# The weights' adjacency buffer goes out in five transfers per flush

## Chip, cores and metric

One core of one Trainium2 chip runs the whole kernel in one launch. The metric is the device time of that execution in microseconds, as a median of several runs. The engines are TensorE (PE in the profile; PEld its weight loads), VectorE (DVE), ScalarE (ACT), GpSimd (POOL) and SyncE (SP), which here only issues transfers; sixteen DMA engines move the data of all queues.

## What is computed

A graph of 3125 nodes with 128 features and 100000 edges, sorted by destination, passes through four residual graph layers. Cut to what matters:

```python
h = relu(layernorm(x)); x = x + L0(h)   # per relation r (8): segment_sum(h[src]*w, dst) @ W[r]
h = relu(layernorm(x)); x = x + L1(h)   # h + alpha * (segment_sum(h[src]*w, dst)/deg @ W.T + b)
h = relu(layernorm(x)); x = x + L2(h)   # two relational layers, 10 relations, mean per relation
h = relu(layernorm(x)); x = x + L3(h)   # mean(h[src]) @ W_rel.T + b + h @ W_root.T, rows normalised
```

L0 and L1 use the same sources, destinations and edge weights `w`. So does the kernel: while it gathers for L0, it also writes down the weighted adjacency matrix, and L1 is then a dense product with that matrix.

## The kernel before

The edges stand in 784 tiles of 128 edges (one per partition), two tiles are a **group** (392 of them), eight groups a **ring** (49), and two rings a **block** of work that belongs to 128 destination nodes (25 blocks; pass 0 finishes 23 of them in its loop). There are five passes: 0 (L0), 1 (L1, dense), 2 and 3 (the two relational layers of L2), and a last one for L3, which is folded into pass 3.

In **pass 0** every engine runs through the groups in the order of the program, and they meet at semaphores:

- GpSimd gathers the 128 source rows of each tile from `tables[0]` in DRAM into the buffer `msg` (`gather`, L530, `work<-node_table,stage` in the profile). `msg` has room for one ring, eight groups. The indices of a pair of groups come from ScalarE (`act_stage_pair`, L682), which copies them into `stage` as soon as TensorE is done with the group eight places earlier (`seg_done`).
- VectorE builds two one-hot matrices per tile (`dve_build`, L1319 and L1337), three groups ahead (`LAG`), and adds TensorE's sums into a window of destination nodes (L1353). Once a block it takes a finished block out of that window, clears it, and combines products (L606, L609 and others).
- ScalarE builds a third one-hot (`act_build`, L657, L667).
- TensorE (`pe_group`) multiplies the gathered rows with the one-hots (L938, L945) and two one-hots with each other (L962), which gives a strip of the adjacency matrix: 25 source blocks x 14 destinations. L967 carries over the first column from the group before. Once a block come the products with the layer's weights (L999).
- ScalarE places that strip in `abuf` (`act_place`, L675), a buffer in SBUF of [128 partitions, 25 source blocks, 2 halves, 96 destinations]. One ring fills one half (`parity`), the next ring the other. Each placement adds 1 to the semaphore `placed`, which begins at `BANKS` = 2.
- SyncE writes a filled half to `adj` in DRAM (`sp_flush_ring`, L406): the **flush**. It waits for the eight placements of the ring (L403), and for the flush before (`flushed`, since neighbouring flushes overlap in `adj`). A DMA adds 16 to its semaphore when it has landed. Before ScalarE places the first strip of a ring, it waits for the flush of the ring two before, which was in the same half (`ring_turns`).

A flush is 128 x 25 = 3200 lines of 96 numbers, 384 B each, 1200 KB. From ring 38 on SyncE also loads, between two flushes, the first chunk of `adj` back into SBUF in five pieces (`sp_load_chunk`, L443), for the dense pass. After the last flush it loads that pass's weights (L377). Passes 2 and 3 gather in the same way and have no flush.

Of the kernel before, what the change touches and what calls it, by code (L numbers as in the profile page):

```python
# [27 lines left out]
RING = 8  # L28
OHRING = 4
BANKS = 2  # L30
# [3 lines left out]
BODY = 16  # L34
HEAD = 24
SLOTS = 4
RW = SLOTS * P + WIN
CAP = 96
# [17 lines left out]
FIN = 24  # L56
TAKEN_BY_ACT = [3]
EXTRA = 8
RELS = [R0, 1, R2, R2, 1]
WEIGHTED = [True, True, False, False, False]  # L60
GATHER = {0: 0, 2: 1, 3: 2}
# [7 lines left out]
def graph_layers(nc, x_in, src_in, dst_in, base_in, type8_in, logit_in, w_in, comp_in, bases_in,  # L69
# [5 lines left out]
    ITER = NG // RING  # L75
    NB = -(-N // P)
# [3 lines left out]
    PIECES = NB // PIECE  # L80
# [4 lines left out]
    EARLY_CHUNK = STEP * RING * 2 * (NB - 2 - PIECES) - LATE >= CHUNK  # L85
# [11 lines left out]
    adj = nc.dram_tensor("adjacency_weights", [P, NB, ND], F32).ap()  # L97

    ctx = ExitStack()
    with ctx:  # L100
        def sb(name, shape, dt=F32):
            return ctx.enter_context(nc.sbuf_tensor(name, shape, dt))

        def sem(name):
            return ctx.enter_context(nc.semaphore(name))
# [4 lines left out]
        src = sb("src", [P, NT + RING * GT], I32)  # L110
        weight = sb("weight", [P, NT + EXTRA])
        local = sb("local", [P, NT + EXTRA])
        key = sb("key", [P, NT + EXTRA])
        type10 = sb("type10", [P, NT + EXTRA])
        stage = sb("stage", [P, RING // PAIR, PAIR * GT], I32)
# [51 lines left out]
        def carve(n, dt=F32):  # L167
            a = agg[:, col[0]:col[0] + n]
            col[0] += n
            assert col[0] <= AGG  # L170
            return a if dt == F32 else a.bitcast(dt)

        def slots(t, n):
            return t.rearrange("p (s n) -> p s n", n=n)
# [4 lines left out]
        ring = slots(ring_w, RW)  # L179
        neglo = carve(NT + EXTRA)  # L180
        akey = carve(NT + EXTRA)
        ckey = carve(NG + EXTRA)
# [9 lines left out]
        abuf = abuf_w.rearrange("p (b s n) -> p b s n", s=2, n=CAP)  # L192
# [48 lines left out]
        def by_relation(n):  # L241
            return agg[:, 0:n * N].rearrange("p (r n) -> p r n", n=N)
# [34 lines left out]
        act_go, dve_go, sp_go = sem("act_go"), sem("dve_go"), sem("sp_go")  # L277
# [4 lines left out]
        placed = sem("placed")  # L282
        flushed = sem("flushed")
# [59 lines left out]
        ROUNDS, before = [], 0  # L343
        for k, relations in [(0, 1)] + list(enumerate(RELS)):
            for first in range(0, relations, at_most):
# [5 lines left out]
        def ring_place(b):  # L351
            at = (b % SLOTS) * P
            return at if isinstance(b, int) else nc.s_assert_within(at, 0, (SLOTS - 1) * P)
# [17 lines left out]
        def load_weights(sp, k):  # L371
# [3 lines left out]
                                   (w3rel_in, w3root_in, b3_in)][k]  # L375
            n = RELS[k]
            sp.dma_start(wts[:, 0:n, :], w_src.rearrange("(r d) f -> d r f", d=F)).then_inc(wload[k], 16)  # L377
# [21 lines left out]
        def sp_flush_ring(sp, r, parity):  # L399

            base = sp.value_load(base_row[0:1, bass.ds(RING * r, 1)], min_val=0, max_val=N - 1)
            sp.wait_ge(placed, RING * r + (BANKS + RING))
            sp.sem_inc(sp_go, 1)  # L403
            sp.wait_ge(flushed, 16 * r)
            sp.sem_inc(sp_go, 1)
            sp.dma_start(adj[:, :, bass.ds(base, CAP)], abuf[:, :, parity, :]).then_inc(flushed, 16)  # L406

        def sp_store_block(sp, k, b):

# [5 lines left out]
        def sp_pass0(sp):  # L415
            for r in range(HEAD // RING):
                sp_flush_ring(sp, r, r % 2)

            def body(j):
                sp_flush_ring(sp, 2 * j + 3, 1)  # L420
                sp_flush_ring(sp, 2 * j + 4, 0)

            early = PIECES if EARLY_CHUNK else 0
            with sp.Fori(0, NB - 2 - early) as j:
                body(j)
            for j in range(NB - 2 - early, NB - 2):

                sp_load_chunk(sp, 0, True, [j - (NB - 2 - early)])
                body(j)

        def sp_pass2(sp):
            with sp.Fori(0, NFULL) as b:
                sp_store_block(sp, 2, b)
            sp_store_block(sp, 2, NFULL)

        def sp_load_chunk(sp, c, first, which=range(PIECES)):

            w = CHUNK if not isinstance(c, int) else min(CHUNK, N - c * CHUNK)
            for p in which:
                if not first:  # L440
                    sp.wait_ge(piece_used, c * PIECES + (p + 1 - PIECES))
                    sp.sem_inc(sp_go, 1)
                sp.dma_start(pieces[:, p, :, 0:w],  # L443
                             adj[:, p * PIECE:(p + 1) * PIECE, bass.ds(c * CHUNK, w)]
                             ).then_inc(piece_loaded[p], 16)

        def sp_dense_pass(sp, k):

            if NFC > 1:
                sp_load_chunk(sp, 1, False)  # L450
                with sp.Fori(1, NFC - 1) as c:
                    sp_load_chunk(sp, c + 1, False)
                    for i in range(SLOTS):
                        sp_store_block(sp, k, SLOTS * c + (i - SLOTS))
            sp_load_chunk(sp, NFC, False)
            for b in range(SLOTS * max(NFC - 2, 0), NB):
                sp_store_block(sp, k, b)

        def sp_last_weights(sp):

            sp.wait_ge(adj_done, OHRING + 2 * NG)
            sp.wait_ge(a_ready, 2 * (NG + LAG))
            sp.wait_ge(lo_ready, 2 * (NG + LAG))
            sp.dma_start(w4, w3rel_in).then_inc(wload[4], 16)
            sp.dma_start(root4, w3root_in).then_inc(wload[4], 16)
            sp.dma_start(bias4, b3_in.partition_broadcast(P)).then_inc(wload[4], 16)
# [12 lines left out]
        def sp_weights(sp, k):  # L479

            sp.wait_ge(prod_done, k * NB + 1)
            sp.wait_ge(comb_done, k * NB + 1)
            load_weights(sp, k)

        def sp_fast(sp):
            sp.wait_ge(fast_ready, 1)
            sp_pass0(sp)

            sp.wait_ge(flushed, 16 * ITER)
            if not EARLY_CHUNK:  # L490
                sp_load_chunk(sp, 0, True)
            sp_weights(sp, 1)
            sp_dense_pass(sp, 1)
            sp_weights(sp, 2)
            sp_pass2(sp)
            sp_weights(sp, 3)
            sp_last_weights(sp)
            sp_leave(sp)
# [94 lines left out]
        def take(engine, k, b):  # L593

            n, q = RELS[k] + (k in COUNTS), GATHER[k] * NB
            slot = ring[:, 0:n, bass.ds(ring_place(b), P)]
# [155 lines left out]
        def act_pass02(act, k):  # L752
            for g in range(LAG):
                act_build(act, k, g, g)
            if k == 2:

                act.wait_ge(stored, 16 * NB * (k - 1))

            def ring_turns(g, parity, flushes, places, b=None, first_turn=0):
                for u in range(RING):  # L760
                    if b is not None:
                        act_finish(act, k, b, first_turn + u)
                    act_build(act, k, g + u + LAG, u + LAG)
                    if u == 0 and flushes is not None:

                        act.wait_ge(flushed, flushes)
                    act_place(act, k, g + u, u, parity, places[u])
                    if u % PAIR == PAIR - 1:
                        act_stage_pair(act, k, g + u, u // PAIR)

            def load(g, n):
                row, top = (place_row, CAP - WIN) if k == 0 else (base_row, N)
                return loads(row, g, n, mybir.EngineType.Activation, top)

            for r in range(HEAD // RING):
                ring_turns(RING * r, r % 2, 16 * (r - 1) if r >= 2 and k == 0 else None, load(RING * r, RING))
            with act.Fori(0, NB - 2) as j:
                ring_turns(BODY * j + HEAD, 1, 32 * j + 32 if k == 0 else None,
                           load(BODY * j + HEAD, RING), j, 0)
                ring_turns(BODY * j + (HEAD + RING), 0, 32 * j + 48 if k == 0 else None,  # L780
                           load(BODY * j + (HEAD + RING), RING), j, RING)
            for b in range(NB - 2, NB):
                for u in range(BODY):
                    act_finish(act, k, b, u)
# [143 lines left out]
        def pe_group(pe, k, g, u, ring_no, parity, carry):  # L928

            gi, n = GATHER[k], RELS[k] * WIN  # L930
            ps = bank[u % BANKS]
# [260 lines left out]
        def pe_transform(pe, k):  # L1192
            aggs = by_relation(RELS[k])
            pe.wait_ge(agg_ready, k + 1)
            if k == 1:
                pe.wait_ge(wload[k], 16 * 2)
            for b in range(NB):
                m, n0 = rows(b), b * P
                if RELS[k] == R2:

# [703 lines left out]
```

## Time and profile before

| | us |
|---|---|
| three runs, median (lowest to highest) | 3438.66 (3431.58 to 3450.05) |
| the profiled execution, its time | 3445.07 |
| its span, first to last instruction | 3443.2 |
| pass 0, first to last flush issue | 105.2 to 1182.8 |
| POOL, PE, DVE, ACT busy | 2295.7, 2473.3, 2091.9, 1559.1 |

The profile is one execution. An engine counts as busy while it runs an instruction; waiting at a semaphore is idle time, and the trace puts it down to what came last ("<-"; "issue" is time without a wait that the profile shows). A gather counts on POOL only while GpSimd issues it; the rows arrive later. PEclk is the share of TensorE's full clock that was granted. The DMA share is the time of all packets over that of 16 engines; packets' times can overlap, so it can pass 1.

### The profile page before, as it was taken

Reading aid. Unit: us, or ns where it says so; the run is one execution under the profiler, and the core shown is the slowest. Engines: PE = TensorE matmul, PEld = TensorE weight load, DVE = VectorE, ACT = ScalarE, POOL = GpSimd, SP = SyncE. Lnnn points to the kernel's source line nnn. Section 1 sums busy time; section 2 is a strip of 40 time slices with the busy share of each in tenths; the row PEclk is TensorE's granted clock in tenths of the full one; section 3 lists DMA queues with packets and bytes.
Section 4 is the critical chain, followed back from the end, with each engine's and each line's share of the span. In section 5 each row is a group of like instructions: output and inputs, shape, how many; then the busy total and the mean of one; then the engine's idle time right before and its main releaser. Section 6 shows DMA issues by size and latency. Waiting matters only on the chain.

```text
span 3443.2 us, 69247 instructions
## 1 busy us (share of the span) xinstructions
PE 2473.3 (72%) x11594; PEld 1753.7 (51%) x11641; DVE 2091.9 (61%) x7308; ACT 1559.1 (45%) x4317; POOL 2295.7 (67%) x2379
## 2 busy tenths in 40 slices
PE   0888888898888997766666666665666666666566
PEld 0666666666666644545445444443444444444443
DVE  7766766676666624566666666665355555555556
ACT  1555655565555413666666666662122222222221
POOL 4676776777766402777777777774777777777770
PEclk9999999999999997677766777776577777777775
DMA  3678777777788883222222222211222212212121
GB/s 120 88 107 103 103 105 101 105 106 99 105 127 124 126 294 115 54 54 54 54 54 54 54 55 54 54 53 47 53 53 53 53 53 52 53 52 53 53 53 24
DMA packets 276078, 272.87 MB, mean 79 GB/s; under 512 B 200662, under 2 KB 217568, under 8 KB 275680
## 3 DMA queue, kind: packets, MB, share of 16 engines
q1 hardware_dynamic: 200544, 116.23, 21.0%
q0 software_dynamic: 75264, 154.29, 20.2%
q14 instruction: 254, 2.08, 0.2%
q8 instruction: 16, 0.26, 0.0%
HBM read 203.75 MB, written 66.61 MB: 79 GB/s over the span
## 4 chain that ended last, share of the span: by engine, by line
POOL 28%; issue 22%; PE 21%; DMA 18%; DVE 5%; ACT 2%; DVEq 1%; ACTq 1%; POOLq 0%; SPq 0%; PEldq 0%
POOL work L530 28%; DMA work<-node_table,stage 18%; PE bank L962 6%; PE bank L938 5%; PE bank L1139 4%; PE bank L1003 2%; PE bank L999 1%; DVE agg L1406 1%; ACT stage L682 1%; PE bank L1066 1%; DVE agg L606 1%; DVEq L646 1%; PE bank L967 1%; ACTq L646 0%; PE bank L945 0%
## 5 line engine op out<-in xcount | busy, mean ns | idle before, releaser
L530 POOL DMA_INDIRECT work<-node_table,stage x2352 | 2284.8, 971 | 1066.6 <-issue 831.2
L938 PE MATMUL bank<-work 128*128 128x140 f32 (+1 forms) x4704 | 1171.8, 369 | 759.9 <-DMA work<-node_table,stage 372.2
L938 PEld LDWEIGHTS bank<-work 128*128 128x128 f32 x4704 | 851.6, 239 | 1031.1 <-issue 457.6
L962 PE MATMUL bank<-agg 128*128 128x350 f32 (+1 forms) x2352 | 839.3, 470 | 0.0
L1321 DVE TENSOR_SCALAR work<-iota,key 128x140 f32<-128x140 f32 x1580 | 409.3, 300 | 354.3 <-issue 267.3
L675 ACT ACTIVATE agg<-bank 128x350 f32 x784 | 372.2, 475 | 552.0 <-PE bank L967 323.3
L657 ACT ACTIVATE agg<-iota,agg 128x128 f32<-128x128 f32 x1580 | 540.4, 391 | 169.8 <-issue 129.5
L1353 DVE TENSOR_TENSOR agg<-agg,bank 128x140 f32 (+1 forms) x1176 | 336.1, 286 | 430.9 <-PE bank L938 376.8
L962 PEld LDWEIGHTS bank<-agg 128*128 128x128 f32 (+1 forms) x2352 | 375.5, 173 | 122.6 <-issue 9.5
L667 ACT ACTIVATE agg<-agg,cols 128x256 f32<-128x256 f32 (+1 forms) x790 | 401.6, 508 | 29.5
L682 ACT ACTIVATE stage<-src 128x4 int32 (+1 forms) x588 | 115.4, 196 | 652.8 <-PE bank L938 652.8
L1337 DVE TENSOR_SCALAR agg<-iota,agg,weight 128x350 f32<-128x350 f32 x790 | 342.7, 476 | 86.6 <-PE bank L967 76.1
L1319 DVE TENSOR_SCALAR work<-iota,key,weight 128x112 f32<-128x112 f32 x790 | 239.0, 356 | 194.6 <-issue 183.1
L1340 DVE TENSOR_SCALAR agg<-iota_h,agg 128x350 bf16<-128x350 f16 x790 | 234.3, 338 | 0.0
L1406 DVE SCALAR_TENSOR_TENSOR agg<-bank,inv,agg 128x128 f32<-128x128 f32 (+1 forms) x500 | 175.3, 351 | 75.2 <-DVE agg L1406 11.6
L967 PEld LDWEIGHTS bank<-agg,ident 128*128 128x128 f32 x782 | 147.9, 194 | 103.5 <-issue 34.4
L1003 PE MATMUL bank<-wts,agg 128*128 128x128 f32 (+1 forms) x1000 | 154.3, 323 | 5.1 <-DVE agg L1377 5.1
L1066 PE MATMUL bank<-agg 128*128 128x512 bf16 (+1 forms) x458 | 146.0, 434 | 15.4 <-DVE hb L1451 9.2
L1003 PEld LDWEIGHTS bank<-wts,agg 128*128 128x128 f32 (+1 forms) x1000 | 147.3, 231 | 7.4 <-issue 5.9
L1139 PE MATMUL bank<-agg,hb 128*128 128x512 f32 (+3 forms) x350 | 143.5, 558 | 6.1 <-ACT agg L838 6.1
L967 PE MATMUL bank<-agg,ident 128*128 x782 | 123.6, 246 | 1.9 <-ACT agg L675 0.8
L703 ACT ACTIVATE cols<-f_mv,cols 128x1 f32<-128x1 f32 (+1 forms) x75 | 22.0, 294 | 224.4 <-DVE f_mv L1420 173.0
(167 smaller groups left out, 1499.4 us busy)
## 6 DMA issues: line engine op xcount, KB each, us to landing
adjacency_weights<-agg SPq DMA_DIRECT2D x49, 1200.0 KB
agg<-adjacency_weights SPq DMA_DIRECT2D x30, 1280.0 KB, 6.2
work<-node_table,stage POOLq DMA_INDIRECT x2352
agg<-in_logits SPq DMA_DIRECT2D x1, 3920.0 KB, 15.1
node_table<-work SPq DMA_DIRECT2D x48, 64.0 KB
out<-x SPq DMA_DIRECT2D x6, 256.0 KB
node_table<-hb SPq DMA_DIRECT2D x4, 320.0 KB
agg<-adjacency_weights SPq DMA_DIRECT2D x5, 132.5 KB, 2.5
```

Source lines behind the costliest of these rows:

```text
L530: return pool.indirect_dma_start(dst, None, table, bass.IndirectOffsetOnAxis(ap=index, axis=0))
L657: act.activation(dist[:, j, :], iota[:, 0:P], ACT.Abs, bias=neglo[:, bass.ds(GT * g + j, 1)]).then_inc(dist_ready, 1)
L667: act.activation(lo, dist[:, :, :], ACT.Relu, bias=ones, scale=-1.0).then_inc(lo_ready, 1)
L675: act.activation(to, bank[2 + u % BANKS][:, 0:NB * WIN].rearrange("p (b n) -> p b n", n=WIN), ACT.Copy).then_inc(placed, 1)
L938: last = pe.matmul(ps[:, 0:n], msg[:, s, :], oh[:, s % (OHRING * GT), 0:n], start=(j == 0), stop=(j == GT - 1))
L962: last = pe.matmul(pa, lo, a, start=(j == 0), stop=(j == GT - 1 and carry is None))
L967: last = pe.matmul(first, ident[:, :], abuf[:, :, before, bass.ds(carry, 1)], start=False, stop=True)
L1003: last = pe.matmul(bank[5 + r // 4][0:m, (r % 4) * F:(r % 4 + 1) * F], S[:, r, 0:m], wts[:, r, :], start=True, stop=True)
L1139: last = pe.matmul(bank[0][:, 0:w], hb[0:m, a, :], pieces[0:m, p, i, 0:w], start=(a == 0), stop=(a == NB - 1))
L1321: last = dve.tensor_scalar(o, iota[:, 0:n], key[:, c], None, ALU.is_equal)
L1337: last = dve.tensor_scalar(a_oh_w[:, s, :], iota[:, 0:NB * WIN], akey[:, c], weight[:, c], ALU.is_equal, ALU.mult)
L1353: dve.tensor_tensor(win, win, ps[:, 0:slices * WIN].rearrange("p (r n) -> p r n", n=WIN), ALU.add).then_inc(acc_done, 1)
```

## The change

`sp_flush_ring` makes five transfers of five source blocks each (128 x 5 lines of 384 B, 240 KB). The first goes out when the ring's eight groups are placed and the flush before has landed, as before; each further one when one more group of the next ring is placed. The last ring of the pass has no next one, and its five go out together. A flush now adds 5 x 16 to `flushed`, and all waits on it are scaled. The lines on `early` make no difference here, since `EARLY_CHUNK` is true.

```diff
+FLUSHES = 5
...
             base = sp.value_load(base_row[0:1, bass.ds(RING * r, 1)], min_val=0, max_val=N - 1)
-            sp.wait_ge(placed, RING * r + (BANKS + RING))
-            sp.sem_inc(sp_go, 1)
-            sp.wait_ge(flushed, 16 * r)
-            sp.sem_inc(sp_go, 1)
-            sp.dma_start(adj[:, :, bass.ds(base, CAP)], abuf[:, :, parity, :]).then_inc(flushed, 16)
+            paced = not (isinstance(r, int) and r == ITER - 1)
+            for p in range(FLUSHES):
+                if p == 0 or paced:
+
+                    sp.wait_ge(placed, RING * r + (BANKS + RING + p))
+                    sp.sem_inc(sp_go, 1)
+                if p == 0:
+                    sp.wait_ge(flushed, 16 * FLUSHES * r)
+                    sp.sem_inc(sp_go, 1)
+                hi = slice(p * NB // FLUSHES, (p + 1) * NB // FLUSHES)
+                sp.dma_start(adj[:, hi, bass.ds(base, CAP)], abuf[:, hi, parity, :]).then_inc(flushed, 16)
...
-            sp.wait_ge(flushed, 16 * ITER)
+            sp.wait_ge(flushed, 16 * FLUSHES * ITER)
...
-                ring_turns(RING * r, r % 2, 16 * (r - 1) if r >= 2 and k == 0 else None, load(RING * r, RING))
+                ring_turns(RING * r, r % 2, 16 * FLUSHES * (r - 1) if r >= 2 and k == 0 else None, load(RING * r, RING))
...
-                ring_turns(BODY * j + HEAD, 1, 32 * j + 32 if k == 0 else None,
+                ring_turns(BODY * j + HEAD, 1, 32 * FLUSHES * j + 32 * FLUSHES if k == 0 else None,
...
-                ring_turns(BODY * j + (HEAD + RING), 0, 32 * j + 48 if k == 0 else None,
+                ring_turns(BODY * j + (HEAD + RING), 0, 32 * FLUSHES * j + 48 * FLUSHES if k == 0 else None,
```

SyncE's queue before, one flush inside the loop of pass 0 (`agg` is the big buffer that holds `abuf`; the brackets name the semaphores that a row waits for):

```order
L401 TENSOR_LOAD base_row
L401 ISA x2
L402 REGISTER_ALU
L404 REGISTER_ALU [waits placed]
L406 REGISTER_ALU [waits flushed]
L406 DMA adjacency_weights<-agg 3200x1x96
```

And in the changed kernel, the first three of the five transfers (two more of the same three rows follow):

```order
L402 TENSOR_LOAD base_row
L402 ISA x2
L407 REGISTER_ALU
L410 REGISTER_ALU [waits placed]
L413 REGISTER_ALU [waits flushed]
L413 DMA adjacency_weights<-agg 128x5x96
L407 REGISTER_ALU
L413 ISA [waits placed]
L413 DMA adjacency_weights<-agg 128x5x96
L407 REGISTER_ALU
L413 ISA [waits placed]
L413 DMA adjacency_weights<-agg 128x5x96
```

One transfer of 3200 lines has become five of 640, and each of the four new ones has a wait for a placement of its own in front of it.

SyncE's queue at the end of the pass, the last flush and what stands behind it, before:

```order
L406 REGISTER_ALU [waits placed,flushed]
L406 DMA adjacency_weights<-agg 3200x1x96
L377 DMA wts<-in_w1t 128x128 [waits comb_done,prod_done,flushed]
L380 DMA bias<-in_b 128x128
L443 DMA agg<-adjacency_weights 128x5x512 [waits piece_used] x5
```

And now:

```order
L413 REGISTER_ALU [waits placed,flushed]
L413 DMA adjacency_weights<-agg 128x5x96
L413 ISA
L413 DMA adjacency_weights<-agg 128x5x96
L413 ISA
L413 DMA adjacency_weights<-agg 128x5x96
L413 ISA
L413 DMA adjacency_weights<-agg 128x5x96
L413 ISA
L413 DMA adjacency_weights<-agg 128x5x96
L378 DMA wts<-in_w1t 128x128 [waits comb_done,prod_done,flushed]
L381 DMA bias<-in_b 128x128
```

Here the five have no waits between them. On the other engines no instruction has moved.

## Rows read from the trace of the kernel before

**Rows 1.** Stretches: length, busy time by engine, granted clock, DMA share, GB/s.

```profile
core 0: us, PE busy (x) PEld busy (x) DVE busy (x) ACT busy (x) POOL busy (x), PEclk, DMA share, GB/s
105.00:1183.00 1078.00, 945.29 (x4996) 685.88 (x4995) 735.17 (x2391) 625.06 (x1774) 746.37 (x758) 0.97 0.80 108
1400.00:2350.00 950.00, 634.72 (x3132) 467.21 (x3133) 599.78 (x2298) 608.35 (x1744) 723.26 (x744) 0.72 0.20 54
2400.00:3360.00 960.00, 608.02 (x2551) 439.28 (x2595) 521.17 (x1851) 217.62 (x512) 725.63 (x770) 0.73 0.20 53
```

**Rows 2.** POOL's gathers and waits, 105 to 1183, then waits of passes 2, 3.

```profile
L530 POOL DMA_INDIRECT work<-node_table,stage x758 | 746.4, 985 | 318.6 <-issue 215.4 <-ACT stage L682 103.1
POOL work L530 <- issue: 215.4, 690, 1.5
POOL work L530 <- ACT stage L682: 103.1, 68, 5.5
...
POOL work L530 <- ACT stage L682: 24.4, 80, 0.3
...
POOL work L530 <- ACT stage L682: 24.7, 81, 0.3
```

**Rows 3.** Chain that ended last, pass 0: start us, us, what.

```profile
218.04 13.62 DMA work<-node_table,stage
...
1138.18 17.45 DMA work<-node_table,stage
```

**Rows 4.** The flush's line over the span, and two issues in SyncE's timeline.

```profile
L406 SPq DMA_DIRECT2D adjacency_weights<-agg x49: 566/572/664, 105.2 to 1182.8; - x49
...
216.59 0.62 SPq L406 DMA_DIRECT2D adjacency_weights<-agg  x1
...
527.90 0.59 SPq L406 DMA_DIRECT2D adjacency_weights<-agg  x1
```

**Rows 5.** The same chain in pass 2.

```profile
1942.65 2.51 DMA work<-node_table,stage
```

**Rows 6.** Stretches behind the flush of 527.90, columns as in rows 1.

```profile
528.00:532.00 4.00, 3.95 (x21) 2.59 (x21) 3.60 (x14) 2.14 (x7) 3.02 (x3) 1.00 0.70 164
532.00:542.00 10.00, 7.26 (x41) 5.31 (x41) 5.86 (x19) 7.40 (x21) 7.70 (x8) 1.00 1.22 112
542.00:544.00 2.00, 2.00 (x8) 1.27 (x9) 0.97 (x3) 0.00 (x0) 1.39 (x3) 0.79 0.43 121
544.00:546.00 2.00, 2.00 (x10) 1.65 (x9) 0.98 (x3) 1.18 (x5) 0.77 (x1) 0.50 0.24 66
```

**Rows 7.** TensorE's timeline, groups' first matmuls: start, us, line [idle before <-releaser].

```profile
505.33 0.69 PE L938 MATMUL bank<-work 128*128 128x112 f32 x4 [1.05 <-issue]
...
513.75 0.67 PE L938 MATMUL bank<-work 128*128 128x112 f32 x4 [1.61 <-issue]
...
527.37 0.69 PE L938 MATMUL bank<-work 128*128 128x112 f32 x4 [0.54 <-issue]
...
536.90 0.67 PE L938 MATMUL bank<-work 128*128 128x112 f32 x4 [0.41 <-issue]
...
539.05 0.45 PE L938 MATMUL bank<-work 128*128 128x112 f32 x2
541.83 0.47 PE L938 MATMUL bank<-work 128*128 128x112 f32 x2 [2.33 <-DMA work<-node_table,stage]
...
550.92 0.69 PE L938 MATMUL bank<-work 128*128 128x112 f32 x4 [1.09 <-issue]
```

**Rows 8.** Timelines at the pass's end: the last gather, TensorE's last group.

```profile
1168.84 1.05 POOL L530 DMA_INDIRECT work<-node_table,stage  x1 [0.30 <-issue]
...
1181.52 0.30 PE L967 MATMUL bank<-agg,ident 128*128 x2
```

**Rows 9.** SyncE's waits (us, times, longest), and the page's shortest load.

```profile
SPq L403 <- ACT agg L675: 982.6, 49, 26.7
...
agg<-adjacency_weights SPq DMA_DIRECT2D x5, 132.5 KB, 2.5
```

**Rows 10.** TensorE's waits for gathers, 1400 to 2350 us.

```profile
PE bank L938 <- DMA work<-node_table,stage: 122.0, 203, 1.6
```

More of the change, by code:

```diff
@@ L421, in body @@
                 sp_flush_ring(sp, 2 * j + 4, 0)
-            early = PIECES if EARLY_CHUNK else 0
+            early = PIECES if EARLY_CHUNK else 1
             with sp.Fori(0, NB - 2 - early) as j:
@@ L426, in sp_pass0 @@
             for j in range(NB - 2 - early, NB - 2):
-                sp_load_chunk(sp, 0, True, [j - (NB - 2 - early)])
+                if EARLY_CHUNK:
+                    sp_load_chunk(sp, 0, True, [j - (NB - 2 - early)])
                 body(j)
```

## Prediction

> **What bounds the kernel now.** I read the table of stretches first, because the change touches one of them only. Flushes go out in pass 0 alone, from 105 to 1183 us, and there the DMA engines are busy 0.80 of the time; in passes 2 and 3, where the same gathers run without flushes, it is 0.20 [rows 1]. So the question is what pass 0 waits for.
>
> Next, who paces it. GpSimd issues all gathers, 32 per block of two rings. In pass 0 one takes 985 ns, and the ordinary gap in front of the next is 215.4 / 690 = 0.31 us; in 68 places the gap is instead a wait for ScalarE's stage copy, 103.1 us together [rows 2]. In passes 2 and 3 the gathers come every 950/744 = 1.28 us and 960/770 = 1.25 us [rows 1], and their stage waits are ordinary gaps (24.4 us in 80, 24.7 in 81) [rows 2]. So in pass 0 GpSimd is stopped by something that the other passes don't have: 103.1 - 68 x 0.31 = **82 us**.
>
> The stage copy waits for the group eight places earlier, so TensorE must have been late. The chain of waits shows why: a gather that GpSimd starts at 218.04 lands 13.62 us later [rows 3], and the flush had gone out 1.45 us before it, at 216.59 [rows 4]. The longest such piece is 17.45 us, and the seven longest pieces of the chain in this pass are all gathers in flight; in pass 2 one lands in 2.51 us [rows 3, 5]. The stretches behind the flush of 527.90 say how it goes: 164 GB/s in the first 4 us, then 112 GB/s for 10 us with a DMA share of 1.22 (the packets' times overlap), and 0.43 and 0.24 from 542 on [rows 4, 6]. A flush thus occupies the engines for some 14 us of the 22.45 us that a ring takes (48 rings from the first issue, at 105.2, to the last, at 1182.8 [rows 4]). TensorE lives on groups that landed before, then stops for 2.33 us in the middle of a group at 541.83 [rows 7], and its granted clock falls to 0.50 (1.2 GHz) in the stretch 544 to 546 [rows 6]. GpSimd, whose slots come free only as TensorE finishes groups, stops behind it.
>
> **What the change does to each part.**
>
> *The blackout.* A piece is 240 KB. In the first 4 us the engines moved 164 x 4 = 656 KB, gathers included, before they slowed [rows 6]; so a piece alone should be past them in about 2 us, and the next one goes out only when a further group is placed, 2.15 us (TensorE from stock, 536.90 to 539.05 [rows 7]) to 2.6 us later. A gather then waits for one piece, not for five: an estimate of 2.5 us [rows 5] plus up to 3, against 13.62. Eight groups of slots at GpSimd's pace are 8 x 2 x 1.3 = 21 us, which such a delay does not use up. So the stage waits should go.
>
> *What then limits.* GpSimd without them: 1078 - 82 = 996 us for 758 gathers, 1.314 us each, 21.0 us a ring, **42.0 us a block**. TensorE and VectorE together: from 505.33 to 539.05 TensorE starts 13 groups and does one block's products without waiting for a DMA, 33.7 us (four of these starts stand in rows 7; that of 539.05 is the 14th); three more groups are 3 x 2.15 = 6.5, and the 1.09 us in front of 550.92 comes once a block [rows 7]: **41.3 us a block**. Before, a block is 2 x 22.45 = 44.9. The two limits lie close, so they will disturb each other now and then; I add 0.4 us to the larger: 42.4. Over 24 blocks that gains 24 x 2.5 = **60 us**. The bounds are 0 (blackout as before) and 82 us (every stage wait gone); I take a value nearer to the upper one, since the first 4 us of a flush [rows 6] are the nearest row to a lone piece.
>
> *The end of the pass.* The last gather is issued at 1168.84, and TensorE's last group ends at 1181.52 + 0.30 [rows 8]: it is late by several groups. If the last gather lands in 2.5 us and two groups are left then (2 x 2.15), the pass ends 7 us after that issue, against 13 now. I take **5 us**, between 0 and 6.
>
> *What is added.* Four more issues per flush, 196 in all, about 0.57 us each at the length of the old one [rows 4], and four waits on placed groups, on a queue that stands 982.6 us waiting for placed groups anyway [rows 9]. Behind SP's waits stand only the next flush and, from ring 38 on, the five loads of the first chunk, which TensorE reads behind the pass's last group and products. The last flush is unpaced: some 4 x 0.57 = 2.3 us later, beside TensorE's own work on that chunk. I cost all this at nothing; with its cover gone it is the 2.3 us. ScalarE waits for a flush where it starts the ring after next in the same buffer. The last piece goes out when four groups of the next ring are placed, so four groups, 10.5 us at 21.0 a ring, are left for it to land. A 132.5 KB load lands in 2.5 us [rows 9]: covered, at nothing.
>
> *The sum.* 60 + 5 = 65 us. The profiled execution takes 3445.07 us, span 3443.2; 3445.1 - 65 = 3380. The median of the runs, 3438.66, is 6.4 us below the profiled one, so the forecast is **3374 us** (3345 to 3405 with the bounds and the spread of the runs).
>
> **A rule against it.** A gather that was issued just behind the flush landed 13.62 us later, about when the flush was over [rows 3, 4]. The Trainium skill, "DMA: Bandwidth & Descriptors", section "Queues, rings and completion order", says instead that each engine takes its queues in turn, packet by packet. By that rule gathers would never have waited for a whole flush, there would be no blackout to break up, and the sum would be 0; the trace disagrees. The same page's rules for kernel authors want transfers joined to 1 MiB or more, with about 2 us fixed for each: by that the five pieces cost 8 us more per flush, which is the second rival's mechanism.
>
> **The rivals.**
>
> *The flush queue never runs empty.* After the first 4 us the engines move 112 GB/s [rows 6]; 240 KB are then 2.2 us, what a group takes. If the engines turn to gathers only when the flush queue is empty, five pieces that follow each other at 2.2 us are one flush of 14 us again. For it: the gather of 218.04 was left out almost from the flush's start [rows 3, 4]. Against it: a flush is fast for 4 us, and TensorE without gathers places nothing, so the pieces would wait too. Gain 0 to 15 us: 3424 to 3439. Chance 0.17. (Without any gain this is also the time by the skill's rule on turns.)
>
> *Pieces in a row, slower than before.* If each piece pays its own landing before the next moves, five pieces take 14 + 4 x 2.5 = 24 us [rows 5, 6] from the flush's issue. It decides once the flush passes 21 us, the time until ScalarE needs that buffer again: then the flush becomes the bound, 24 us a ring against 22.45, 48 x 1.55 = 74 us: 3513; at 23 us it would be 3465. For it: once the first 4 us are over, a flush moves no more than 112 GB/s with its gathers. Against it: nothing but placed groups holds a piece back. Chance 0.08.
>
> *TensorE's clock.* Once GpSimd paces the pass, TensorE waits a little for nearly every group. In pass 2 it does so 203 times and is granted 0.72; in pass 0 it is 0.97 [rows 1, 10]. Of the 41.3 us of a block, 1.61 + 0.54 + 0.41 + 1.09 = 3.65 us are idle [rows 7] and 37.65 work; granted 0.93 the work would take 40.5, the block 44.1, and 24 x 0.8 = 19 us would be left to gain: about 3419. Against it: a TensorE that falls behind finds its gathers landed and stops waiting. Chance 0.05.
>
> **How the numbers follow.** Forecast 0.70, the rivals 0.17, 0.08 and 0.05. The range reaches from 3345 up into the first rival, to 3432: it holds nearly all of the forecast, the clock's case and over half of the first rival, about 0.8. What a measurement can tell from no change is 0.5%, 17 us, so faster means below 3421.5: the forecast, the clock's case for the most part, a little of the first rival: 0.76. Within 0.5%: 0.15. Slower: 0.09.
>
> **What would show it.** In the profile after: the stage waits of GpSimd in pass 0 fall from 103.1 us in 68 to ordinary gaps; the chain's longest gather pieces are below 8 us; the time from first to last flush falls from 1077.6 to about 1015 us; passes 2 and 3 keep their time. It is wrong if gathers still land 13 us after a flush's first piece (first rival), or if ScalarE's copies into the buffer wait for the flush (second).

## Result and profile after

The changed kernel takes 3402.38 us (median of four runs, 3397.37 to 3414.79), the kernel before 3435.12 beside it (four runs, 3429.35 to 3450.05): ratio 0.9916, interval 0.9894 to 0.9938. It is faster, as forecast, but by 33 us and not by 65: half of the gain is missing. (A ratio is estimated from the single executions and need not be the quotient of the two medians, here 0.9905; by the ratio the gain is 29 us.) Ratios leave out an execution that took over 1.5% more than its kernel's fastest; there was one, the profiled execution of run e4 below (3544.27 us). On a second chip the ratio is 0.997 (0.9958 to 0.9983), on a third 0.9908 (0.9877 to 0.9939). The changed kernel takes 3401 to 3404 us on all three; it is the kernel before that differs, 3411.5 to 3439.1.

The profiled execution after took 3414.79 us, span 3413.0, so 30.2 us less span. Lines of the shared code stand 8 further down: L530 is L538, L938 is L946, L1319 is L1327, L682 is L690; the flush's L406 is L413. First the table of stretches of the changed kernel, with those three that answer to [rows 1]:

```profile
105.00:1155.00 1050.00, 938.28 (x5002) 685.33 (x5002) 737.09 (x2391) 624.98 (x1774) 748.06 (x758) 0.97 0.58 111
1372.00:2322.00 950.00, 616.10 (x3131) 451.15 (x3129) 600.98 (x2298) 606.71 (x1744) 723.34 (x744) 0.75 0.20 54
2372.00:3332.00 960.00, 617.73 (x2595) 444.58 (x2595) 520.91 (x1849) 217.84 (x513) 725.95 (x769) 0.73 0.20 53
```

The same 758 gathers of pass 0 now fit in 1050 us instead of 1078; passes 2 and 3 issue what they did (744 and 769 gathers). The flush's line over the span, in the changed kernel:

```profile
L413 SPq DMA_DIRECT2D adjacency_weights<-agg x245: 372/372/456, 104.8 to 1154.7; - x123
```

First to last issue takes 1049.9 us, against 1077.6 before [rows 4] and the 1015 that the prediction named. At the pass's end GpSimd's last gather and TensorE's last group read so in the changed kernel's timelines:

```profile
1138.79 1.04 POOL L538 DMA_INDIRECT work<-node_table,stage  x1 [0.30 <-issue]
...
1151.02 0.30 PE L975 MATMUL bank<-agg,ident 128*128 x2
```

The last gather comes 30.05 us earlier than in [rows 8] and the last group 30.50 us earlier: all of the gain is made inside pass 0, before its last gather. Behind that gather stand 12.53 us, where 12.98 stood. The waits in pass 0 of the changed kernel (us in all, times, longest):

```profile
DVE work L1327 <- issue: 120.2, 68, 4.9
PE bank L946 <- issue: 108.4, 114, 5.8
DVE work L1327 <- PE bank L953: 81.1, 28, 5.2
POOL work L538 <- ACT stage L690: 71.1, 59, 5.6
```

There is no wait of TensorE for a gather any more. GpSimd still stops for ScalarE's stage 71.1 us in 59, though; it was 103.1 in 68 [rows 2]. And in the chain that ended last, the longest piece of a gather in flight is now near the end of pass 3:

```profile
3332.85 4.03 DMA work<-node_table,stage
```

No piece of 13 or 17 us [rows 3] is left. So the lateness of the gathers went as forecast, and something else keeps TensorE, and through it ScalarE and GpSimd, waiting. Two timelines show where. VectorE at the start of a block (where its loop turns), in the kernel before as it was profiled again on the third chip:

```profile
547.59 0.27 DVE L1353 TENSOR_TENSOR agg<-agg,bank 128x126 f32 x1
552.37 0.58 DVE L1319 TENSOR_SCALAR work<-iota,key,weight 128x112 f32<-128x112 f32 x2 [4.52 <-issue]
```

The same place in the changed kernel:

```profile
539.20 0.27 DVE L1361 TENSOR_TENSOR agg<-agg,bank 128x126 f32 x1
544.50 0.58 DVE L1327 TENSOR_SCALAR work<-iota,key,weight 128x112 f32<-128x112 f32 x2 [5.03 <-PE bank L953]
545.71 1.05 DVE L1345 TENSOR_SCALAR agg<-iota,agg,weight 128x350 f32<-128x350 f32 x2 [0.63 <-issue]
```

VectorE stands 5.03 us where it stood 4.52, and 0.63 more a little later. (The trace puts the first down to TensorE; by the program, what VectorE waits for there is the group whose sums it had added just before, at 539.20.) TensorE's groups there, in the changed kernel:

```profile
541.39 0.69 PE L946 MATMUL bank<-work 128*128 128x112 f32 x4 [1.09 <-issue]
543.57 0.68 PE L946 MATMUL bank<-work 128*128 128x112 f32 x4
547.05 0.67 PE L946 MATMUL bank<-work 128*128 128x112 f32 x4 [1.03 <-issue]
551.06 0.67 PE L946 MATMUL bank<-work 128*128 128x112 f32 x4 [1.70 <-issue]
```

Its sums go to two banks in turn, so the third group of the block (547.05) can't start before VectorE has added the first. Right behind that its granted clock falls, in the same kernel's table of stretches:

```profile
552.70:556.10 3.40, 3.40 (x12) 2.46 (x11) 2.03 (x8) 1.67 (x5) 2.07 (x3) 0.50 0.49 109
```

That is 1.2 GHz for 3.4 us (1.00 in the 11.5 us before).

### The profile page after: what moved, and what is told of

It is laid out like the page before. It is cut to its first block, busy times and chain, and to the rows that moved or that the text cites. A ratio compares the mean times of both kernels' runs of the same rounds, so it can differ in the third digit from the quotient of the medians.

```text
span 3413.0 us, 70217 instructions
## 1 busy us (share of the span) xinstructions
PE 2457.0 (72%) x11640; PEld 1743.4 (51%) x11641; DVE 2094.2 (61%) x7308; ACT 1557.6 (46%) x4317; POOL 2298.0 (67%) x2379
## 4 chain that ended last, share of the span: by engine, by line
PE 35%; POOL 25%; issue 21%; DMA 8%; DVE 6%; ACT 2%; DVEq 1%; ACTq 1%; POOLq 0%; SPq 0%; PEldq 0%
POOL work L538 25%; PE bank L970 15%; PE bank L946 9%; DMA work<-node_table,stage 8%; PE bank L1147 4%; PE bank L1011 2%; PE bank L975 2%; PE bank L1007 1%; PE bank L953 1%; DVE agg L614 1%; PE bank L1074 1%; DVE agg L1414 1%; ACT stage L690 1%; DVE work L1327 0%; DVEq L654 0%
## 5 line engine op out<-in xcount | busy, mean ns | idle before, releaser
L538 POOL DMA_INDIRECT work<-node_table,stage x2352 | 2287.1, 972 | 1035.0 <-issue 835.5
L946 PE MATMUL bank<-work 128*128 128x140 f32 (+1 forms) x4704 | 1154.7, 365 | 754.7 <-DMA work<-node_table,stage 328.1
L946 PEld LDWEIGHTS bank<-work 128*128 128x128 f32 x4704 | 840.0, 236 | 1020.7 <-issue 462.9
L970 PE MATMUL bank<-agg 128*128 128x350 f32 (+1 forms) x2352 | 826.0, 464 | 0.0
L690 ACT ACTIVATE stage<-src 128x4 int32 (+1 forms) x588 | 115.4, 196 | 649.1 <-PE bank L946 647.6
L1327 DVE TENSOR_SCALAR work<-iota,key,weight 128x112 f32<-128x112 f32 x790 | 240.9, 358 | 206.6 <-issue 121.4
L975 PEld LDWEIGHTS bank<-agg,ident 128*128 128x128 f32 x782 | 148.9, 195 | 101.7 <-issue 32.9
L1074 PE MATMUL bank<-agg 128*128 128x512 bf16 (+1 forms) x504 | 160.6, 440 | 10.6 <-DVE hb L1459 10.6
L975 PE MATMUL bank<-agg,ident 128*128 x782 | 124.6, 247 | 0.8
```

The costliest lines, as they stand in the source:

```text
L538: return pool.indirect_dma_start(dst, None, table, bass.IndirectOffsetOnAxis(ap=index, axis=0))
L946: last = pe.matmul(ps[:, 0:n], msg[:, s, :], oh[:, s % (OHRING * GT), 0:n], start=(j == 0), stop=(j == GT - 1))
L970: last = pe.matmul(pa, lo, a, start=(j == 0), stop=(j == GT - 1 and carry is None))
L975: last = pe.matmul(first, ident[:, :], abuf[:, :, before, bass.ds(carry, 1)], start=False, stop=True)
```

## Experiments

Two theories came first. **V**: the pass is now bound by VectorE and TensorE, which take longer for a block than I had reckoned, whatever the flush does. **G**: the flush's traffic still slows the gathers. A third, **F**, grew out of the first four runs. Medians are given with their ratio to the kernel before on the same chip; the experiments, e1 to e15, ran on several chips.

**No flush at all** (e1; the change with the transfer replaced by its signal; the dense pass reads other data, by a second edit not shown, since adjacency never reaches DRAM):

```diff
-                sp.dma_start(adj[:, hi, bass.ds(base, CAP)], abuf[:, hi, parity, :]).then_inc(flushed, 16)
+                sp.sem_inc(flushed, 16)
```

> The changed kernel without the flush's transfers: SyncE adds to the semaphore instead, nothing is written to the adjacency tensor, and the loads of the dense pass read the same number of bytes from the logits. Theory V (in the changed kernel TensorE and VectorE set the pace of pass 0 around the block boundary, at 44.2 us a block; what lateness of gathers is left costs nothing): 3395 to 3405 us, GpSimd's stage waits in pass 0 stay near 70 us. Rival G (gathers that still land in 4.0 us on the mean and 8.8 at most, against 2.5, are what holds GpSimd back): the stage waits vanish and about 50 us go, 3345 to 3360.

3375.91 us, ratio 0.9868 (0.9844 to 0.9892). Waits from 105 to 1100 us:

```profile
PE bank L946 <- issue: 87.7, 96, 5.6
POOL work L538 <- ACT stage L690: 29.0, 58, 5.3
```

Between the two theories' times, with stage waits that are nearly ordinary gaps, as G said. The flush still costs the changed kernel 25 to 28 us (3401.12 and 3404.30 on other chips, below), though TensorE never waits for a gather.

**Pieces without pacing** (e2; `paced = False`: the five go out in a row):

> The changed kernel with the five transfers of a flush issued one behind the other, without the waits on further groups. Theory B (a gather waits for every byte of the flush that was queued before it, so the pacing does it): gathers land up to 13 us late again, and the time is that of the kernel before, 3428 to 3442 us. Rival S (the engines change over to the gathers between two transfers, so the split alone does it): 3397 to 3410 us, longest gathers about 8 us.

3400.17 us, ratio 0.994 (0.992 to 0.9961): as good as the change elsewhere (3401 to 3404; it did not run on this chip). Averaged over the trace's landings a gather of pass 0 takes 6.4 us here, near the 7.1 before and far from the 4.0 of the change, and the longest 15.5, not the 8 of theory S: S had the time right, B the lateness. But TensorE waits for gathers only this much (105 to 1100 us):

```profile
PE bank L946 <- DMA work<-node_table,stage: 4.6, 6, 1.7
```

Lateness costs only what goes beyond TensorE's stock of landed groups. So the five-fold split gives the gain; the pacing adds little.

**ScalarE takes the finished block from VectorE**, in the change (e3) and in the kernel before (e4):

```diff
-TAKEN_BY_ACT = [3]
+TAKEN_BY_ACT = [0, 3]
```

> The changed kernel with ScalarE instead of VectorE taking the finished block out of the ring in pass 0 (TAKEN_BY_ACT = [0, 3]: a copy of 1.34 us and a clearing of 0.83 us per block move). Theory V: VectorE was the late one at the block boundary, so TensorE's stall of 1.70 us and the drop of its clock behind it go, 1.7 to 3.3 us a block over 23 blocks: 3330 to 3365 us. Rival G (late gathers are the bound): no change, 3395 to 3408.

> The same edit on the kernel before, with its flush in one transfer. Theory V with the blackout as a bound of its own in the kernel before: TensorE stands still for the flush in any case, and VectorE catches up there, so little is gained, 0 to 20 us: 3415 to 3438. If the two costs simply add: as much as in the changed kernel, 40 us or more, 3395 or below.

3389.35 us for the change so edited (0.9911; 0.9885 to 0.9936), 3521.36 for the kernel before so edited (3490.58 to 3544.27; ratio 1.0262; 1.0192 to 1.0332). Relieving VectorE of 2.2 us a block helps little, against V, and makes the kernel before some 80 us slower than either expectation allowed. In the second, whose profiled run took 3544.27 us, VectorE stands for up to 10 us without a wait that the profile shows:

```profile
DVE agg L1337 <- issue: 75.0, 16, 10.1
```

That is a large part of the 14 us for which a whole flush holds the engines [rows 6]. This led to **theory F**: at a loop's edge an engine must fetch instructions, in 8 KB packets of queue q14, over the same DMA engines as the flush. A flush starts when a ring is placed, and every second ring ends with a block, 2 us behind VectorE's last addition. The changed kernel's trace has four such packets around each edge (in the kernel before, the fourth comes 13 to 19 us behind the addition); the third starts 3.40 us after that addition in the kernel before (average of 21 blocks), 3.26 without a flush, 4.05 in the changed kernel. In the kernel before it starts ahead of the flush's first packet at 10 of these 21 edges, and some 0.1 us behind it on the mean; in the changed kernel at none, and 0.94 us behind. In e4 it lands 4.5 to 14.3 us behind the addition, and the second one-hot of VectorE's turn (L1337) follows it by 1.5 to 4.2 us at every edge (correlation of the two times 0.99 over 22 edges). A packet does not name its engine, so F needed tests.

**Pieces moved away from the edge**, for the flushes at a block's start (parity 0, e5), and, as the control, for those in mid-block (parity 1, e6), beside the change itself (e8); the edit of e5, with `parity == 1` in e6:

```diff
+PIECE_AT = [2, 2, 3, 3, 4]
...
-                    sp.wait_ge(placed, RING * r + (BANKS + RING + p))
+                    at = PIECE_AT[p] if paced and parity == 0 else p
+                    sp.wait_ge(placed, RING * r + (BANKS + RING + at))
```

> The five pieces of the flushes that begin at a block boundary (parity 0) start when groups 2, 2, 3, 3 and 4 of the next ring are placed, instead of 0 to 4; the other flushes stay as in the change. Theory F (in the change the flush's first pieces meet the instruction fetches that TensorE and VectorE make at their loops' edges, VectorE comes back later, and TensorE, with two PSUM banks, stands and loses its clock): the first pieces now come after the edge, VectorE's gap at the edge falls from 4.9 to about 4.4 us, TensorE's waits behind it by 1.0 to 1.4 us in each of 23 blocks, so the time is 20 to 35 us under the change's, 3365 to 3385 us, and fewer of the clock's drops than the change's 18. Theory C (the flush's traffic costs the same wherever in the ring it lies): the change's time within 8 us, 3394 to 3410 us.

> The same delay for the other half of the flushes alone, those that begin in the middle of a block (parity 1), where no engine is at its loop's edge. Theory F: nothing is moved away from an instruction fetch, so the time is the change's within 8 us, 3394 to 3410 us, and VectorE's gap stays at 4.9 us. A theory that the later start helps by itself (the gathers get a head start on each flush): 10 to 18 us less, half of what a delay of all flushes would give, and as much as the delay at the block boundaries gives.

> The change itself, unaltered, on the chip of these three runs, so that their differences can be read against it without the difference between chips: 0.9916 of the kernel before, within 0.002.

On one chip: late at the block 3382.35 us, the change 3401.12, late in mid-block 3459.31 (kernel before 3411.54; ratios 0.9915, 0.997 and 1.0145, with intervals of at most 0.0024 to either side). The first gains **18.8 us**, just under the 20 to 35 that F asked, and its gap at the edge falls to 4.53 us, from 4.70. (The two profiled executions differ by only 5.8 us, since that of the change was its fastest, and the clock falls 8 times in the loop in both, not less often as F had said.) The control was expected unchanged and lost 58 us, and its trace says why: its pieces come later, so the flush's tail now reaches into the block's edge. From 4 to 1 us before the end of VectorE's last addition of a block the flush takes 0.78 to 1.10 of the 16 engines there (by the microsecond, averages of 21 blocks), and 0.00 to 0.17 in the change on that chip. VectorE's return at the same kind of place, late at the block:

```profile
531.21 0.58 DVE L1329 TENSOR_SCALAR work<-iota,key,weight 128x112 f32<-128x112 f32 x2 [4.43 <-issue]
```

and late in mid-block:

```profile
559.91 0.59 DVE L1329 TENSOR_SCALAR work<-iota,key,weight 128x112 f32<-128x112 f32 x2 [6.41 <-issue]
```

Traffic taken from the edge shortens the stand, traffic brought to it lengthens it. That a later flush helps by itself falls with the control.

**VectorE without an edge**: its loop over the blocks of pass 0 written out, in the change (on two chips, e7 and e14) and in the kernel before (on two, e9 and e15).

```diff
-            with dve.Fori(int(k == 3), NB - 2) as j:
-                turns(BODY * j + HEAD, BODY, j)
+            if k == 0:
+                for j in range(NB - 2):
+                    turns(BODY * j + HEAD, BODY, j)
+            else:
+                with dve.Fori(int(k == 3), NB - 2) as j:
+                    turns(BODY * j + HEAD, BODY, j)
```

> The change, with VectorE's loop over the blocks of pass 0 written out, so that VectorE meets no loop edge between blocks in this pass. Theory F: the 4.9 us gap of VectorE and TensorE's stalls behind it (1.1 us at the third group of a block, and about half of 1.9 at the fourth) go, and with them the clock's drop; then GpSimd's 42 us a block is the bound: 3355 to 3380 us. Rival: VectorE's instructions must still be fetched, now all along the block and through every piece of the flush, and each late fetch stops it: the change's time or more, 3395 to 3450 us.

3363.53 us, ratio 0.9861 (0.9837 to 0.9885), 37.6 under the change on that chip, as F said. The instruction queue of the changed kernel, on its page:

```profile
q14 instruction: 256, 2.10, 0.2%
```

and with VectorE written out:

```profile
q14 instruction: 175, 1.43, 0.1%
```

81 packets fewer: the 23 blocks of pass 0 took 118 and now take 36. So most of the packets there are VectorE's.

> The kernel before, whole flushes, with VectorE's loop over the blocks of pass 0 written out. Theory F (the change is worth what was forecast where VectorE has no loop edge for the pieces to fall upon): the gathers held behind the whole flush still stop TensorE near the end of each ring by 2 to 2.6 us a block, while the edge is gone, so this kernel is 30 to 60 us slower than the change with VectorE written out, ratio to before 0.990 to 1.005, and the waits of TensorE for gathers (40 us in the profile of before) are all there. Rival (the pieces gain little even then, the whole flush's lateness having slack of its own): within 10 us of the change with VectorE written out, ratio 0.984 to 0.989.

The kernel before, so edited: 3403.20 us, ratio 0.9947 (0.9928 to 0.9966), 37 to 40 over the change so edited, but on other chips. So the four corners were run on one (e12 to e15):

> The kernel before, unaltered, profiled on the chip of the next three, so that the four make a table of two by two: whole flush or pieces, VectorE looped or written out. Theory F: block of pass 0 between 43.5 and 45 us in its profile, its waits at the end of the ring those of the first profile (TensorE for gathers about 40 us in the pass), so that the gain of the change on this chip lies in these waits, and what it gives back in the group after VectorE's edge. Rival (the gain differs between chips because the whole flush does not hold the gathers so long on some): TensorE's waits for gathers here under 20 us.

> The change. No waits of TensorE for gathers, VectorE's gap at its edge 4.7 to 4.9 us against 4.4 to 4.5 in the kernel before, and 15 to 35 us under the kernel before, 0.990 to 0.996.

> The change with VectorE written out in pass 0: 30 to 45 us under the change (what its edge costs beside the pieces), and 25 to 40 us under the next kernel (what the pieces are worth where VectorE has no edge).

> The kernel before with VectorE written out in pass 0: 10 to 25 us under the kernel before. If the edge cost both kernels alike (so that the pieces gave nothing back there), it would be 30 to 45 us under, as much as the change gains by it, and the pieces would be worth the same in both rows of the table.

```
median us (ratio to before)    VectorE looped     VectorE written out    gained by writing out
whole flush                    3437.58 (0.9988)   3418.89 (0.9951)       18.7
five pieces                    3404.30 (0.9908)   3365.88 (0.9795)       38.4
gained by the pieces           33.3               53.0
```

Each ratio's interval is 0.0021 to 0.0031 to either side, 7 to 11 us; by the ratios the pieces are worth 54 and 28 us. The pieces are worth **53 us where VectorE has no edge and 33 where it has one** (more than the 25 to 40 expected without an edge); 20 us are given back at the edge. That is about what moving the pieces won back (18.8, on another chip). The parts, averaged from the starts of TensorE's groups over 21 blocks of each trace:

```
                               VectorE's   TensorE's step to the group            block
                               gap, us     3rd   4th   5th   6th   7th   15th  16th   us
whole, looped (e12)            4.47        2.60  3.91  2.46  4.55  2.39  3.32  2.55   44.10
pieces, looped (e13)           4.76        3.02  3.98  3.02  4.63  2.18  2.16  2.16   43.43
whole, written out (e15)       1.22        2.44  2.16  2.75  4.46  3.10  3.44  2.67   43.40
pieces, written out (e14)      1.24        2.49  2.16  2.76  4.27  2.18  2.24  2.47   41.46
pieces late at block (e5)      4.53        2.40  3.97  2.61  4.56  2.18  2.16  2.16   42.31
pieces late in mid-block (e6)  6.58        4.72  4.01  3.05  4.41  2.18  2.16  2.16   45.55
```

First two rows: the pieces win 1.76 us a block at the 7th, 15th and 16th group (the lateness behind the whole flush) and lose 1.13 at the 3rd to 6th (the edge). Written out, nothing is lost there. The block's 0.67 us make 15 of the 25 us by which these two executions differ, the medians 33: the parts show where the time goes, the medians how much. (In e8, the change on its other chip, the block is 42.66 us and the 3rd group's step 2.73.) The waits (105 to 1100 us) of the whole flush, looped:

```profile
POOL work L530 <- ACT stage L682: 81.7, 67, 4.9
PE bank L938 <- issue: 75.5, 91, 1.7
PE bank L938 <- DMA work<-node_table,stage: 28.4, 31, 2.2
```

of the pieces, looped:

```profile
PE bank L946 <- issue: 97.9, 105, 5.8
POOL work L538 <- ACT stage L690: 60.5, 52, 5.6
```

of the whole flush, written out:

```profile
POOL work L530 <- ACT stage L682: 72.5, 75, 5.5
PE bank L938 <- DMA work<-node_table,stage: 44.4, 35, 3.7
PE bank L938 <- issue: 33.4, 58, 5.6
```

and of the pieces, written out:

```profile
PE bank L946 <- issue: 37.9, 66, 5.9
POOL work L538 <- ACT stage L690: 19.1, 49, 4.5
PE bank L946 <- DMA work<-node_table,stage: 16.0, 20, 2.5
```

With the loop, the split takes 28.4 us of TensorE's waits for gathers away and adds 22.4 of "issue" behind VectorE; without it, the stage waits fall to 19.1 us in 49, near the ordinary gaps that were forecast. The pieces written out issue their first and last flush so:

```profile
L413 SPq DMA_DIRECT2D adjacency_weights<-agg x245: 372/372/465, 105.0 to 1103.3; - x123
```

998.3 us, under the 1015 that the prediction named. e12's waits for gathers (28.4) and its blocks (44.10) answer its second question: the whole flush holds them on this chip too, somewhat less than in the first profile (36.2 in the same stretch). Why the kernel before was 27 us faster on one chip than on another stays open; no profile of it was taken there.

**No flush, VectorE written out** (e11):

> VectorE written out, and no flush at all (the buffer never goes to HBM and the dense pass reads the logits instead, so its output is not the reference's). Theory F: with VectorE's edge gone the pieces cost next to nothing: within 12 us of the change with VectorE written out, ratio to before 0.982 to 0.987. Rival (the flush costs by its traffic on the gathers, not by the edge): 20 us or more under it, ratio below 0.980.

3355.36 us, 8 and 11 under the two runs with pieces, as F said; its ratio, 0.9809 (0.9781 to 0.9837), says less, since the kernel before differs between chips. So of the 27 us that the paced flush costs the looped kernel, some 16 to 19 go through the edge; these sums run across chips.

**ScalarE's copy on top** (e10; the written-out change with `TAKEN_BY_ACT = [0, 3]`):

> The change, VectorE written out in pass 0, and ScalarE making the copy of the finished block's sums (2.2 us a block) that VectorE made. TensorE's wait of about 2.3 us at the sixth group of a block shrinks or moves; GpSimd, which waits for ScalarE's stage only 25 us in the pass with VectorE written out, bounds the gain: 0 to 20 us under that kernel, ratio to before 0.980 to 0.986. If ScalarE's extra work makes its stage late instead: 5 to 15 us over it.

3417.66 us, ratio 0.9992 (0.9979 to 1.0004): 52 and 54 over the two runs of the kernel without it (on other chips), a miss beyond what was allowed. TensorE's steps to the 5th and 6th group grow to 4.82 and 5.52 us, and GpSimd's stage waits to 79.6 us in 62. ScalarE also empties TensorE's adjacency banks, and a copy of 2.2 us in its way would do this: TensorE's waits at that point (L975) grow from 5.0 us in 12 to 19.2 in 22, which is not enough to show it.

This kernel's page holds a test of F that was not planned:

```profile
q14 instruction: 64, 0.52, 0.1%
```

The packets that are missing against 175 are those of pass 2, whose loops stand in this kernel as they stood in the other. VectorE's loop over 23 blocks of pass 2 sees 115 packets in e14 and 5 in e10, and VectorE's gap at its edges there is 4.55 and 1.93 us (averages of 21). So the packets belong to VectorE's stand, and the loop's size alone does not tell whether it is fetched again. Why it is not in e10 stays open. Pass 2 takes as long in both, for GpSimd paces it: 943 and 946 us for these blocks.

The best kernel of the study is the change with VectorE written out: 3365.88 us, 2.1% under the kernel before and 1.1% under the change.

## Why the prediction was right and wrong

- *The blackout goes*: right. TensorE's waits for gathers are gone, and no long piece is left in the chain.
- *"So the stage waits should go"*: wrong. 71.1 us of 103.1 stayed, because ScalarE's stage waits for TensorE, whatever TensorE is late for. Only with VectorE written out (19.1 in 49), or without any flush (29.0 in 58), did they come near ordinary gaps.
- *"TensorE and VectorE together: 41.3 us a block"* is **the step that failed**. I read it off one block of the kernel before [rows 7] and took VectorE's stand of 4.4 us at its edge for a fixed part of the block. With no flush at all the looped block is 41.9 us (e1), so the sum itself was near. But the stand is as short beside the whole flush by luck: that flush's first packet comes 3.26 us behind VectorE's addition and the third instruction packet at 3.40. With pieces the flush's first packet comes at 3.11 and the instruction packet at 4.05, behind it at every edge. The stand lengthens, and TensorE with its two banks follows: 43.4 us a block (e13), 43.7 in the first profile after, 42.7 in e8. Taken away from the edge or without one, the pieces reach 42.3 and 41.5, about the forecast 42.4. The 0.4 us that I added for the two limits' disturbing each other was meant for something like this; the edge alone took 1.13 a block in e13.
- *60 us over the blocks*: with VectorE written out the split is worth 53 in all; with the loop 33, and 10 on the chip where the kernel before was fastest. That I summed against a profiled run with blocks of 44.9, where a later one had 44.1, made the term up to 18 us too large on its own (0.8 x 23).
- *The end of the pass, 5 us*: it gave 0.45 (12.98 to 12.53).
- *Added issues at nothing*: right; each took 0.37 us on a queue that waits for placements.
- *The rivals*: the first (no lateness removed) and the second (the flush becomes the bound) did not come. The third named the clock; its time, 3419, is nearer than the forecast, but by luck: over the pass TensorE is granted 0.97, as before, and not 0.93. The clock does fall to 0.50 in the loop's 23 blocks, 17 times in the profile after, 15 in e13 and 8 in e8, each time 9 to 14 us behind VectorE's edge and not because gathers are short; in the two profiles of the kernel before it falls 17 and 14 times. None of the three named the instructions' own transfers.
- *The rule on turns*: the Trainium skill, "DMA: Bandwidth & Descriptors", section "Queues, rings and completion order", has engines alternate between queues packet by packet. The trace goes on disagreeing for a whole flush: over the 21 blocks of e12, gathers take under 0.02 of the engines from 4 to 11 us behind the block's last addition. In the same stretch five unpaced pieces leave them 0.04 to 0.26 (e2). Behind the whole flush in mid-block gathers are shut out for 4 us only and take 0.06 to 0.29 in the five that follow, so the disagreement is not complete; why the two flushes differ stays open. For the highest bandwidth the Trainium skill, same page, section "Rules for kernel authors", asks for 1 MiB or more per transfer. That would have kept the 1200 KB flush; here 5 x 240 KB won 33 to 53 us.

## What to carry to other kernels

Before a large transfer is split or moved, look at what shares its DMA engines besides data: an engine's loop edge can show in the timeline as a stand without a visible wait (VectorE's, 4.4 us here), and a transfer timed to the block's end can meet it. Place background traffic a few groups behind such an edge, or write out the loop of the engine that others wait for. And price a removed wait by the consumer that stands next, at its worst block: late gathers cost nothing until the stock of landed groups is used up.

## What the hardware showed beyond that

- A change of half a microsecond in the fetch at one engine's edge (third packet at 3.91 us in e13, 3.40 in e12) went with 1.1 us a block downstream, with two banks between the engines and a clock that falls to 0.50 for 3.4 us in the block shown. In e8, where the third packet starts at 3.74, the same steps add up to 0.35 us more than in e12.
- When the fetch falls behind a whole flush, the engine can stand for 10.1 us (e4). There the third packet starts 4.1 us or more behind the addition, 0.7 us or more behind the flush's first packet; in the kernel before it starts at 3.40, within 0.3 us of the flush's first packet at most edges. It escaped that by about a microsecond.
- Straight code fetched fewer packets than the loop (36 against 118 in the 23 blocks of pass 0). A loop need not be fetched again at each turn: pass 3's took 5 packets in 23 blocks in the changed kernel, and pass 2's took 115 in e14 and 5 in e10 with the same loops. The stand is 4.55 us with the packets and 1.93 without.
